# Two-layer graph network, one core: last tile's transfers in two pieces, weight loads behind the first stage's stores, two rows per partition, a semaphore per chunk

## The chip, the cores and the metric

The kernel runs on one NeuronCore of a Trainium2 chip. The metric is device time in microseconds (us), as the median of several executions. "Granted clock" is the share of full speed that TensorE's throttle let through, 1.00 being 2.4 GHz and 0.50 being 1.2 GHz.

## What is computed

Node features x are 6250 x 512 in fp32; there are 106250 edges with a source, a destination and a weight, sorted by destination. Two layers follow each other:

```python
h = jnp.maximum(_layernorm(x, axis=-1), 0.0)
x = x + segment_sum((h @ W0)[src] * edge_weight[:, None], dst)
h = jnp.maximum(_layernorm(x, axis=-1), 0.0)
x = x + relu(segment_sum((h @ W1)[src] * edge_weight[:, None], dst) + b)
```

The kernel gathers rows of h, sums them by destination, and multiplies the sums by W afterwards; that is the same sum in another order.

## The kernel before

**Names.** There are 49 tiles of 128 nodes (`TILES`); the last has `REST` = 106 rows. Edges are cut into 832 chunks of 128 (`CHUNKS`); 4 chunks (`GC`) make a group, 4 groups (`GB`) a block, so a layer has 52 blocks, 208 groups. `h_dram[l]` holds the normalised rows of layer l as two f16 halves (a value and its remainder), 1024 elements or 2 KB a row.

**First stage (to about 96 us).** 24 steps of two tiles, and the last tile alone. SP loads x (L256, 512 KB a step, the last tile L281), VectorE (DVE) takes moments (L790, L795, L800, L802), ScalarE (ACT) applies them (L504), DVE and GpSimd (POOL) form the remainder (L808, L814, L373), and SP stores to `h_dram[0]` (L261, the last tile L285). The weights `wmat` (two of 1 MB) are loaded at L287, into the same memory that the stage used for its rows, and SP then waits for all stores (L290) and loads the first tiles of x for the residual (L294). In the same stage the edge tables are turned, and a flag is worked out that selects the fast path.

**A layer.** POOL waits until `h_dram[l]` is whole (`h_ready`: the same store semaphores) and then runs over blocks and groups. For each group it waits for the sum of the group four back, since the 16 chunk buffers `rows` are used in turn, and issues four indirect DMAs (L451), each gathering 128 rows of 2 KB. All four add to one semaphore per group number, `s_rows[q]`. The indices of a block come from `idx_now`, copied by DVE (L946) a block ahead; the first copy of the first layer stands at the start of DVE's part for the fast path.

TensorE (PE) in `add_up` waits until all four chunks of a group have landed and multiplies each by a one-hot weight matrix `hot3` (8 matmuls of 128x512, L704). ACT copies the sum out (L602), PE folds it (`fold_up`, L715), DVE adds it into `aggT` (L959). DVE makes `hot3` in two steps, a comparison (L934) and a multiply (L939); the multiply for group g+4 waits for the sum of group g. Six blocks behind, a finished tile of 128 nodes is staged by ACT (L566), multiplied by W (`project`, L686, 8 matmul instructions), and finished by DVE (`finish_first`: L889, L891, L894, L897, L899, L904, L907; `finish_second`: L914, L920) with ACT between. SP stores h (L299), y (L304) or the output (L309), and loads the next tile (L294). At a layer's end the last three tiles are finished one after the other; the second layer's POOL then waits for all stores of `h_dram[1]`.

**What sets the order.** Each engine's program is written out by hand, and engines meet by semaphores only. SP issues in program order and a wait there holds everything behind it. The last tile's loads and stores use buffer number 2 and move 106 rows in one DMA.

Of the kernel before, what the change touches and what calls it, by code (L numbers as in the profile page):

```python
# [23 lines left out]
def gnn_kernel(nc, x, src, dst, edge_weight, w_first, w_second, bias, out):  # L24
# [37 lines left out]
    with ctx:  # L62
# [179 lines left out]
        def node_rows(ap, t):  # L242
            n0, n = whole(t)
            return ap[bass.ds(n0, n), :]


        @block.sync
        def _(sp):
            xg = x[0:STEPS * LN * P, :].rearrange("(s t p) d -> s p t d", t=LN, p=P)
            hg = h_dram[0][0:STEPS * LN * P, :].rearrange("(s t p) d -> s p t d", t=LN, p=P)  # L250

# [32 lines left out]
            sp.wait_ge(s_lnlo0, STEPS + 1)  # L284
            sp.dma_start(h_dram[0][N - REST:N, :], ln_pair[0:REST, 0, 0, :]).then_inc(s_lnst[0], 16)  # L285
            for l in range(2):
                sp.dma_start(wmat[:, l], wm[l].rearrange("(k p) d -> p k d", p=P)).then_inc(s_wld, 16)  # L287

            for b in range(XB):
                sp.wait_ge(s_lnst[b], ln_stored_all(b))  # L290

            def load(l, t, b):
                n0, n = whole(t)
                sp.dma_start(xt[0:n, b, :], node_rows(x if l == 0 else y_dram, t)).then_inc(s_ld[l][b], 16)  # L294

            def store_h(t, b):
                n0, n = whole(t)
                sp.wait_ge(s_lo, t + 1)
                sp.dma_start(node_rows(h_dram[1], t), pair[0:n, b, :]).then_inc(s_hst[b], 16)  # L299

            def store_y(t, b):
                n0, n = whole(t)
                sp.wait_ge(s_pair, START + t + 1)
                sp.dma_start(node_rows(y_dram, t), xt[0:n, b, :]).then_inc(s_yst[b], 16)  # L304

            def store_second(t, b):
                n0, n = whole(t)
                sp.wait_ge(s_out, t + 1)
                sp.dma_start(node_rows(out, t), out_t[0:n, b, :]).then_inc(s_ost[b], 16)  # L309

# [37 lines left out]
        def _(pool):  # L348
# [311 lines left out]
        def _(pe):  # L660
# [109 lines left out]
        def _(dve):  # L770
# [40 lines left out]
            def ln_high(b, k):  # L811

                dve.wait_ge(s_lnh1, k + 1)
                nc.vector.tensor_copy(ln_pair[:, b, 1, 0:D], ln_h[:, b, 1, :]).then_inc(s_lnhi, 1)  # L814

            def ahead_again():

# [126 lines left out]

            def stage_indices(l, bl, b):
                nc.vector.tensor_copy(idx_now[:, b, :], idxT[:, bass.ds(bl * BLOCK, BLOCK)]).then_inc(s_idx, 1)  # L946

            with dve.If(flag == 1):
                stage_indices(0, 0, 0)
                dve.wait_ge(s_zero, STEPS - XB)  # L950
                for k in range(AHEAD):
                    make_hot(0, k, k)
                for l in range(2):
# [8 lines left out]
                    def ending(t, step):  # L962

                        end = t == TILES - 1
                        finish(l, l * TILES + t, t % 2, 2 if end else t % 2, 16 if end else 16 * (t // 2 + 1),
                               None if end else 16 * (t // 2), (step,))
# [44 lines left out]
            with dve.Else():  # L1011
# [3 lines left out]
                for l in range(2):  # L1015
# [35 lines left out]
                    finish(l, l * TILES + TILES - 1, 0, 2, 16, None)  # L1051

# [20 lines left out]
```

## Time and profile before

| what | value |
|---|---|
| runs | 2293.68, 2295.85, 2299.18 us (median 2295.85) |
| profiled execution, given by its span | 2298.1 us |
| PE busy | 1712.9 us (75%) |
| POOL busy | 1701.0 us (74%) |
| DVE busy | 814.5 us (35%) |
| ACT busy | 469.6 us (20%) |
| mean granted clock | 0.872 |

The span runs from the first to the last instruction of the profiled execution, and the table has no other time for it. "Busy" of POOL here is nearly all time in the indirect DMA instruction L451, in which it writes the descriptors of a gather; "idle ended by issue" is time in which an engine waited for nothing that the profile can name. A chain of work lists what released what, back from the end.

### The profile page before, as it was taken

What the parts mean: (1) busy time and instruction counts of PE and PEld (TensorE: products, weight loads), DVE (VectorE), ACT (ScalarE), POOL (GpSimd) and SP (SyncE); (2) the same over time, 40 slices, a digit from 0 to 9 for tenths busy, and PEclk for the clock granted to TensorE, in tenths of its full rate; (3) what the DMA queues carried; (4) which work ended last, traced back from release to release, by engine and by line L of the source; (5) the groups of instructions that cost most, each with busy time, mean ns of one, the idle gap of its engine ahead of it and who ended that gap; (6) DMA issues with size and microseconds to landing.
All of it is one profiled execution on the core that took longest, in us unless ns stands there. A gap on an engine that the chain in (4) does not pass through costs nothing.

```text
span 2298.1 us, 27933 instructions
## 1 busy us (share of the span) xinstructions
PE 1712.9 (75%) x7465; PEld 968.0 (42%) x7465; DVE 814.5 (35%) x2020; ACT 469.6 (20%) x810; POOL 1701.0 (74%) x1727
## 2 busy tenths in 40 slices
PE   1177877887788777887766778877888888777787
PEld 0044444444444444444433444444444445444443
DVE  8522334433433344334442232333332333323332
ACT  7411122222221222122221111111111111111111
POOL 6677777777777777777737777777777777777774
PEclk9977899888987899888986787999887888889999
DMA  8877778777777777777757777777777777777775
GB/s 306 272 206 204 231 243 244 233 234 239 237 233 243 242 244 233 241 241 241 241 164 217 204 224 222 233 231 232 223 229 233 233 229 225 224 232 232 232 230 164
DMA packets 185265, 529.82 MB, mean 231 GB/s; under 512 B 31354, under 2 KB 33844, under 8 KB 185242
## 3 DMA queue, kind: packets, MB, share of 16 engines
q0 software_dynamic: 133120, 436.31, 65.3%
q1 hardware_dynamic: 52122, 93.25, 11.4%
q8 instruction: 8, 0.13, 0.0%
q14 instruction: 15, 0.12, 0.0%
HBM read 478.24 MB, written 51.20 MB: 230 GB/s over the span
## 4 chain that ended last, share of the span: by engine, by line
PE 31%; POOL 26%; issue 21%; DMA 16%; DVE 4%; ACT 1%; DVEq 1%; SPq 1%; POOLq 0%; ACTq 0%
POOL rows L451 26%; PE ps L704 17%; DMA rows<-h_dram,idx_now 15%; PE ps L686 8%; PE ps L715 5%; DMA scratch<-in_x_dram 1%; DVE stats L790 1%; DVE scratch L808 1%; DVE scratch L934 0%; DVEq L974 0%; DVE scratch L939 0%; DMA h_dram<-scratch 0%; ACT wmat L504 0%; ACT scratch L602 0%; DVE stats L891 0%
## 5 line engine op out<-in xcount | busy, mean ns | idle before, releaser
L451 POOL DMA_INDIRECT rows<-h_dram,idx_now x1664 | 1641.9, 987 | 544.2 <-issue 504.4
L704 PE MATMUL ps<-rows,scratch 128*128 128x512 f16 x3328 | 969.3, 444 | 511.9 <-DMA rows<-h_dram,idx_now 466.5
L704 PEld LDWEIGHTS ps<-rows,scratch 128*128 128x128 bf16 x3328 | 346.5, 112 | 1014.7 <-issue 716.2
L602 ACT ACTIVATE scratch<-ps 128x512 f32<-128x512 f32 x416 | 246.7, 593 | 1474.7 <-PE ps L704 1474.6
L715 PEld LDWEIGHTS ps<-fold,scratch 128*128 128x128 f32 x3328 | 483.8, 211 | 84.9 <-issue 26.6
L715 PE MATMUL ps<-fold,scratch 128*128 128x42 f32 x3328 | 450.6, 290 | 10.2 <-ACT scratch L602 10.2
L939 DVE TENSOR_TENSOR scratch<-scratch,w 128x504 bf16<-128x504 bf16 x419 | 287.2, 685 | 468.3 <-PE ps L704 406.0
L686 PE MATMUL ps<-wmat,scratch 128*128 128x512 f32 x752 | 383.1, 656 | 0.3 <-ACT scratch L566 0.3
L686 PEld LDWEIGHTS ps<-wmat,scratch 128*128 128x128 f32 x752 | 150.6, 211 | 158.2 <-issue 157.8
L889 DVE TENSOR_TENSOR scratch<-scratch,ps 128x512 f32<-128x512 f32 x49 | 33.7, 688 | 465.8 <-PE ps L686 465.8
L959 DVE TENSOR_TENSOR aggT<-aggT,ps 128x168 f32 x416 | 135.6, 326 | 120.2 <-PE ps L715 113.1
L934 DVE TENSOR_TENSOR scratch<-iota_w,relT 128x168 bf16<-128x168 bf16 x419 | 138.1, 330 | 45.7 <-issue 44.0
L914 DVE TENSOR_TENSOR scratch<-ps,scratch 128x512 f32<-128x512 f32 x49 | 33.9, 692 | 339.3 <-PE ps L686 339.3
L576 ACT ACTIVATE std<-mv,eps 128x1 f32<-128x1 f32 x49 | 14.4, 294 | 294.5 <-DVE mv L894 294.5
L566 ACT ACTIVATE scratch<-aggT 128x512 f32 (+1 forms) x94 | 58.5, 622 | 1.2 <-DVE aggT L959 1.2
L373 POOL TENSOR_TENSOR scratch<-wmat,scratch 128x512 f16<-128x512 f32 x24 | 27.8, 1159 | 28.1 <-DVE scratch L814 28.1
L584 ACT ACTIVATE scratch<-scratch,shift,rstd 128x512 f32<-128x512 f32 x49 | 39.9, 814 | 21.0 <-DVE shift L899 20.6
L504 ACT ACTIVATE wmat<-scratch,shift,rstd 128x512 f32<-128x512 f32 x49 | 39.4, 804 | 12.1 <-DVE shift L802 12.0
L585 ACT ACTIVATE scratch<-scratch,shift,rstd 128x512 f16<-128x512 f32 x49 | 39.2, 799 | 0.0
L904 DVE TENSOR_TENSOR scratch<-scratch 128x512 f16<-128x512 f32 x49 | 33.9, 692 | 8.4 <-ACT scratch L585 7.8
L891 DVE BATCH_NORM_STATS2 stats<-scratch 128x6 f32<-128x512 f32 x49 | 34.1, 695 | 1.7
L920 DVE SCALAR_TENSOR_TENSOR scratch<-scratch 128x512 f32<-128x512 f32 x49 | 33.6, 685 | 0.1
(68 smaller groups left out, 290.8 us busy)
## 6 DMA issues: line engine op xcount, KB each, us to landing
rows<-h_dram,idx_now POOLq DMA_INDIRECT x1664, 3.7
scratch<-in_x_dram SPq DMA_DIRECT2D x24, 512.0 KB, 5.0
h_dram<-scratch SPq DMA_DIRECT2D x24, 512.0 KB, 3.7
scratch<-in_x_dram SPq DMA_DIRECT2D x48, 256.0 KB, 4.4
h_dram<-scratch SPq DMA_DIRECT2D x48, 256.0 KB, 3.4
y_dram<-scratch SPq DMA_DIRECT2D x48, 256.0 KB, 4.6
scratch<-y_dram SPq DMA_DIRECT2D x48, 256.0 KB, 5.0
out_dram<-scratch SPq DMA_DIRECT2D x48, 256.0 KB, 3.6
```

Source lines behind the costliest of these rows:

```text
L451: pool.indirect_dma_start(out=rows[:, k, :], out_offset=None, in_=h_dram[l][:, :], in_offset=bass.IndirectOffsetOnAxis(ap=idx_now[:, m, k: ...
L504: ins = act.activation(o, ln_x[:, b, i, :], ACT.Relu, bias=shift[:, b, i:i + 1], scale=rstd[:, b, i:i + 1])
L566: act.activation(stage[:, b], aggT[:, :, bass.ds(t * P, P)], ACT.Copy).then_inc(s_stage, 1)
L584: act.activation(ht[:, b, :], xt[:, b, :], ACT.Relu, bias=shift[:, b, 0:1], scale=rstd[:, b, 0:1])
L585: act.activation(pair[:, b, 0:D], xt[:, b, :], ACT.Relu, bias=shift[:, b, 0:1], scale=rstd[:, b, 0:1]).then_inc(s_h, 1)
L602: act.activation(agg[:, q % 2, :], ps[:, q, :], ACT.Copy).then_inc(s_evac, 1)
L686: last = nc.tensor.matmul(ps[:, 6 + b, :], sums(k), wmat[:, l, k, :], start=(k == 0), stop=(k == KD - 1))
L704: last = nc.tensor.matmul(ps[:, q, :], hot3[:, q, c, :], rows[:, q * GC + c, part_ * D:(part_ + 1) * D], start=(c == 0 and part_ == 0), st ...
L715: last = nc.tensor.matmul(ps[:, 4 + q % 2, k * WIN:(k + 1) * WIN], agg[:, q % 2, k * P:(k + 1) * P], fold[:, :], start=True, stop=True)
L934: nc.vector.tensor_tensor(hot[:, q % 2], iota_w[:, :].unsqueeze(1).to_broadcast([P, GC, WIN]), relT[:, bass.ds(c, GC)].unsqueeze(2).to_bro ...
L939: nc.vector.tensor_tensor(hot3[:, q, :, 0:3 * WIN].rearrange("p c (a j) -> p c a j", a=3), hot[:, q % 2].unsqueeze(2).to_broadcast([P, GC, ...
L959: nc.vector.tensor_tensor(cols, cols, ps[:, 4 + q % 2, 0:KD * WIN].rearrange("p (k j) -> p k j", k=KD), ALU.add).then_inc(s_add, 1)
```

## The change

Four edits. (1) Every load and store of the last tile is cut into pieces of 96 and 10 rows, each with its own 16 counts on the semaphore; the counts waited for go up with it. (2) SP waits for the first stage's stores before it issues the weight loads, not after. (3) In the first stage a partition holds two consecutive rows of x and of h, so that a step's load is one run of 4 KB for each partition in place of two runs of 2 KB; which row lies in which partition changes, and the rows end at the same place in `h_dram[0]`. (4) There is a semaphore for each of the 16 chunk buffers, and PE waits for a chunk right ahead of its two matmuls. With (4) the first copy of the indices is moved from the start of the fast path into the first stage.

```diff
-        s_rows = [sem(f"rows_gathered{b}") for b in range(GB)]
+        s_rows = [sem(f"rows_gathered{k}") for k in range(BLOCK)]
...
-            return 16 * (1 if b == 2 else PAIRS)
+            return 16 * (2 if b == 2 else PAIRS)
 
         def ln_stored_all(b):
-            return 16 * (ROUNDS + (b == 0))
-
-        def whole(t):
-
-            return t * P, (REST if isinstance(t, int) and t == TILES - 1 else P)
+            return 16 * (ROUNDS + 2 * (b == 0))
+
+        def pieces(t):
+
+            if isinstance(t, int) and t == TILES - 1:
+                cut = REST // 16 * 16
+                return [(0, cut), (cut, REST - cut)]
+            return [(0, P)]
...
-            xg = x[0:STEPS * LN * P, :].rearrange("(s t p) d -> s p t d", t=LN, p=P)
-            hg = h_dram[0][0:STEPS * LN * P, :].rearrange("(s t p) d -> s p t d", t=LN, p=P)
+            xg = x[0:STEPS * LN * P, :].rearrange("(s p t) d -> s p t d", t=LN, p=P)
+            hg = h_dram[0][0:STEPS * LN * P, :].rearrange("(s p t) d -> s p t d", t=LN, p=P)
...
-            sp.dma_start(h_dram[0][N - REST:N, :], ln_pair[0:REST, 0, 0, :]).then_inc(s_lnst[0], 16)
+            for p0, n in pieces(TILES - 1):
+                sp.dma_start(node_rows(h_dram[0], TILES - 1, p0, n), ln_pair[p0:p0 + n, 0, 0, :]).then_inc(s_lnst[0], 16)
+
+            for b in range(XB):
+                sp.wait_ge(s_lnst[b], ln_stored_all(b))
             for l in range(2):
                 sp.dma_start(wmat[:, l], wm[l].rearrange("(k p) d -> p k d", p=P)).then_inc(s_wld, 16)
 
-            for b in range(XB):
-                sp.wait_ge(s_lnst[b], ln_stored_all(b))
-
             def load(l, t, b):
-                n0, n = whole(t)
-                sp.dma_start(xt[0:n, b, :], node_rows(x if l == 0 else y_dram, t)).then_inc(s_ld[l][b], 16)
+                for p0, n in pieces(t):
+                    sp.dma_start(xt[p0:p0 + n, b, :], node_rows(x if l == 0 else y_dram, t, p0, n)).then_inc(s_ld[l][b], 16)
...
-                                    ).then_inc(s_rows[q], 16)
+                                    ).then_inc(s_rows[k], 16)
...
-                        pe.wait_ge(s_rows[q], 16 * GC * (l * BLOCKS + bl + 1))
                         pe.wait_ge(s_hot3, START + g + 1)
                         pe.wait_ge(s_evac, START + g + 1 - GB)
                         for c in range(GC):
+                            pe.wait_ge(s_rows[q * GC + c], 16 * (l * BLOCKS + bl + 1))
...
             ahead_again()
+            stage_indices(0, 0, 0)
```

`store_h`, `store_y` and `store_second` are cut into pieces in the same way as `load`. The first load of the last tile in the first stage (L281) stays one DMA of 106 rows.

**SP at the end of the first stage.** Rows are DMA issues; `ln_pair_stored` are the semaphores of the stores to `h_dram[0]`. Before:

```order
L285 DMA h_dram<-scratch 106x1024 [waits ln_remainder_first_tile]
L287 DMA wmat<-in_L_gnn_weight_dram 128x4x512
L287 DMA wmat<-in_L_gnn_W_dram 128x4x512
L294 DMA scratch<-in_x_dram 128x512 [waits ln_pair_stored2,ln_pair_stored3,ln_pair_stored1,ln_pair_stored0]
L294 DMA scratch<-in_x_dram 128x512
```

and of the change:

```order
L288 DMA h_dram<-scratch 96x1024 [waits ln_remainder_first_tile]
L288 DMA h_dram<-scratch 10x1024
L293 DMA wmat<-in_L_gnn_weight_dram 128x4x512 [waits ln_pair_stored2,ln_pair_stored3,ln_pair_stored1,ln_pair_stored0]
L293 DMA wmat<-in_L_gnn_W_dram 128x4x512
L297 DMA scratch<-in_x_dram 128x512 x2
```

The wait for the stores has moved ahead of the two weight loads, and the store of 106 rows is two.

**PE in a group of the loop**, from `add_up` on, with the numbers of semaphores. Before:

```order
L700 REGISTER_ALU [waits rows_gathered1]
L701 REGISTER_ALU [waits weights_in_place]
L704 MATMUL ps<-rows,scratch 128x512 [waits sum_copied]
L704 MATMUL ps<-rows,scratch 128x512 x7
L713 REGISTER_ALU [waits sum_copied]
```

and of the change:

```order
L703 REGISTER_ALU [waits weights_in_place]
L707 MATMUL ps<-rows,scratch 128x512 [waits rows_gathered4,sum_copied]
L707 MATMUL ps<-rows,scratch 128x512
L707 MATMUL ps<-rows,scratch 128x512 [waits rows_gathered5]
L707 MATMUL ps<-rows,scratch 128x512
L707 MATMUL ps<-rows,scratch 128x512 [waits rows_gathered6]
L707 MATMUL ps<-rows,scratch 128x512
L707 MATMUL ps<-rows,scratch 128x512 [waits rows_gathered7]
L707 MATMUL ps<-rows,scratch 128x512
L716 REGISTER_ALU [waits sum_copied]
```

The one wait ahead of eight matmuls has become four, each ahead of two.

## Rows read from the trace of the kernel before

**Rows 1.** Page, parts 1 and 2: busy us; 40 slices of the span.
```profile
PE 1712.9 (75%) x7465; PEld 968.0 (42%) x7465; DVE 814.5 (35%) x2020; ACT 469.6 (20%) x810; POOL 1701.0 (74%) x1727
...
PEclk9977899888987899888986787999887888889999
```

**Rows 2.** Waits: who waited for whom, us in total, times, longest.
```profile
POOL rows L451 <- issue: 504.4, 1561, 28.9
PE ps L704 <- DMA rows<-h_dram,idx_now: 466.5, 179, 47.5
...
POOL rows L451 <- PE ps L704: 21.3, 70, 0.3
```

**Rows 3.** Line L451 alone: duration in ns; below, issue to landing.
```profile
L451 POOL DMA_INDIRECT rows<-h_dram,idx_now x1664: 945/949/1470, 97.3 to 2273.8; - x185
...
DMA to landing us min/median/max: 3.4/3.7/5.8
```

**Rows 4.** Windows of the two layers, line L451: stretch, POOL busy, granted clock, DMA.
```profile
97.30:1177.70 1080.40, 827.06 (x832) 0.87 0.79 236
1206.50:2274.80 1068.30, 814.86 (x832) 0.86 0.77 227
```

**Rows 5.** Timeline at two gathers: start, us, engine, line.
```profile
129.28 0.68 DVE L939 TENSOR_TENSOR scratch<-scratch,w 128x504 bf16<-128x504 bf16 x1 [5.28 <-PE ps L704]
129.37 1.43 POOL L451 DMA_INDIRECT rows<-h_dram,idx_now  x1 [0.30 <-PE ps L704]
...
1015.01 0.95 POOL L451 DMA_INDIRECT rows<-h_dram,idx_now  x1 [0.30 <-issue]
```

**Rows 6.** Page, part 5: the multiply that makes `hot3`.
```profile
L939 DVE TENSOR_TENSOR scratch<-scratch,w 128x504 bf16<-128x504 bf16 x419 | 287.2, 685 | 468.3 <-PE ps L704 406.0
```

**Rows 7.** Timeline, end of the first stage.
```profile
76.10 0.27 SPq L281 DMA_DIRECT2D scratch<-in_x_dram  x1
...
84.08 0.69 DVE L790 BATCH_NORM_STATS2 stats<-scratch 128x6 f32<-128x512 f32 x1 [0.88 <-DMA scratch<-in_x_dram]
...
84.52 3.45 SPq L261 DMA_DIRECT2D h_dram<-scratch  x2
...
88.25 0.26 SPq L285 DMA_DIRECT2D h_dram<-scratch  x1
...
93.64 0.68 DVE L939 TENSOR_TENSOR scratch<-scratch,w 128x504 bf16<-128x504 bf16 x1
...
96.11 1.15 SPq L294 DMA_DIRECT2D scratch<-in_x_dram  x3
...
97.32 1.12 POOL L451 DMA_INDIRECT rows<-h_dram,idx_now  x1 [8.73 <-DVE idx_now L946]
```

**Rows 8.** Page, part 6: the first stage's stores, KB each, median us to landing.
```profile
h_dram<-scratch SPq DMA_DIRECT2D x24, 512.0 KB, 3.7
```

**Rows 9.** Chain of work at the end of layer one: start, us, what.
```profile
1176.70 5.85 DMA rows<-h_dram,idx_now
1182.59 1.90 PE ps L704 x8
...
1198.74 6.69 DMA h_dram<-scratch
...
1206.57 0.95 POOL rows L451
```

**Rows 10.** Landing of the 128-row h store at 1197.07 (line L299, that stretch).
```profile
DMA to landing us min/median/max: 2.0/2.0/2.0
```

**Rows 11.** Windows, end of the kernel: us, busy of five engines, clock, DMA share, GB/s.
```profile
2278.00:2291.00 13.00, 10.81 (x40) 5.66 (x40) 4.03 (x7) 0.60 (x1) 0.00 (x0) 1.00 0.11 42
2293.00:2297.00 4.00, 0.00 (x0) 0.00 (x0) 0.00 (x0) 0.00 (x0) 0.00 (x0) 0.58 0.13 42
```

**Rows 12.** SP's waits, its wait at the end of the kernel.
```profile
SPq L344 <- DMA out_dram<-scratch: 6.4, 1, 6.4
```

**Rows 13.** Timeline of SP, the last output stores: start, us.
```profile
2282.00 9.26 SPq L309 DMA_DIRECT2D out_dram<-scratch  x3
```

**Rows 14.** Timeline: the first eight matmuls of L704.
```profile
107.25 3.59 PE L704 MATMUL ps<-rows,scratch 128*128 128x512 f16 x8 [47.51 <-DMA rows<-h_dram,idx_now]
```

More of the change, by code:

```diff
@@ L231, in stored_all, with node_rows @@
         def stored_all(b):
-            return 16 * (1 if b == 2 else PAIRS)
+            return 16 * (2 if b == 2 else PAIRS)
         def ln_stored_all(b):
-            return 16 * (ROUNDS + (b == 0))
-        def whole(t):
-            return t * P, (REST if isinstance(t, int) and t == TILES - 1 else P)
-        def node_rows(ap, t):
-            n0, n = whole(t)
-            return ap[bass.ds(n0, n), :]
+            return 16 * (ROUNDS + 2 * (b == 0))
[4 more added lines that the diff above has]
+            return [(0, P)]
+        def node_rows(ap, t, p0, n):
+            return ap[bass.ds(t * P + p0, n), :]
         @block.sync
         def _(sp):
-            xg = x[0:STEPS * LN * P, :].rearrange("(s t p) d -> s p t d", t=LN, p=P)
-            hg = h_dram[0][0:STEPS * LN * P, :].rearrange("(s t p) d -> s p t d", t=LN, p=P)
+            xg = x[0:STEPS * LN * P, :].rearrange("(s p t) d -> s p t d", t=LN, p=P)
+            hg = h_dram[0][0:STEPS * LN * P, :].rearrange("(s p t) d -> s p t d", t=LN, p=P)
             def step_of(ap, step):
@@ L284, in _ @@
             sp.wait_ge(s_lnlo0, STEPS + 1)
-            sp.dma_start(h_dram[0][N - REST:N, :], ln_pair[0:REST, 0, 0, :]).then_inc(s_lnst[0], 16)
+            for p0, n in pieces(TILES - 1):
+                sp.dma_start(node_rows(h_dram[0], TILES - 1, p0, n), ln_pair[p0:p0 + n, 0, 0, :]).then_inc(s_lnst[0], 16)
+            for b in range(XB):
+                sp.wait_ge(s_lnst[b], ln_stored_all(b))
             for l in range(2):
                 sp.dma_start(wmat[:, l], wm[l].rearrange("(k p) d -> p k d", p=P)).then_inc(s_wld, 16)
-            for b in range(XB):
-                sp.wait_ge(s_lnst[b], ln_stored_all(b))
             def load(l, t, b):
-                n0, n = whole(t)
-                sp.dma_start(xt[0:n, b, :], node_rows(x if l == 0 else y_dram, t)).then_inc(s_ld[l][b], 16)
+                for p0, n in pieces(t):
+                    sp.dma_start(xt[p0:p0 + n, b, :], node_rows(x if l == 0 else y_dram, t, p0, n)).then_inc(s_ld[l][b], 16)
             def store_h(t, b):
-                n0, n = whole(t)
                 sp.wait_ge(s_lo, t + 1)
-                sp.dma_start(node_rows(h_dram[1], t), pair[0:n, b, :]).then_inc(s_hst[b], 16)
+                for p0, n in pieces(t):
+                    sp.dma_start(node_rows(h_dram[1], t, p0, n), pair[p0:p0 + n, b, :]).then_inc(s_hst[b], 16)
             def store_y(t, b):
-                n0, n = whole(t)
                 sp.wait_ge(s_pair, START + t + 1)
-                sp.dma_start(node_rows(y_dram, t), xt[0:n, b, :]).then_inc(s_yst[b], 16)
+                for p0, n in pieces(t):
+                    sp.dma_start(node_rows(y_dram, t, p0, n), xt[p0:p0 + n, b, :]).then_inc(s_yst[b], 16)
             def store_second(t, b):
-                n0, n = whole(t)
                 sp.wait_ge(s_out, t + 1)
-                sp.dma_start(node_rows(out, t), out_t[0:n, b, :]).then_inc(s_ost[b], 16)
+                for p0, n in pieces(t):
+                    sp.dma_start(node_rows(out, t, p0, n), out_t[p0:p0 + n, b, :]).then_inc(s_ost[b], 16)
             for l in range(2):
@@ L814, in ln_high, with stage_indices @@
                 nc.vector.tensor_copy(ln_pair[:, b, 1, 0:D], ln_h[:, b, 1, :]).then_inc(s_lnhi, 1)
+            def stage_indices(l, bl, b):
+                nc.vector.tensor_copy(idx_now[:, b, :], idxT[:, bass.ds(bl * BLOCK, BLOCK)]).then_inc(s_idx, 1)
             def ahead_again():
@@ L943, in make_hot @@
                     ALU.mult).then_inc(s_hot3, 1)
-            def stage_indices(l, bl, b):
-                nc.vector.tensor_copy(idx_now[:, b, :], idxT[:, bass.ds(bl * BLOCK, BLOCK)]).then_inc(s_idx, 1)
             with dve.If(flag == 1):
-                stage_indices(0, 0, 0)
                 dve.wait_ge(s_zero, STEPS - XB)
@@ L964, in ending @@
                         end = t == TILES - 1
-                        finish(l, l * TILES + t, t % 2, 2 if end else t % 2, 16 if end else 16 * (t // 2 + 1),
+                        finish(l, l * TILES + t, t % 2, 2 if end else t % 2, 32 if end else 16 * (t // 2 + 1),
                                None if end else 16 * (t // 2), (step,))
@@ L1050, in _ @@
                             finish(l, l * TILES + 2 * j + b, b, b, 16 * (j + 1), 16 * j)
-                    finish(l, l * TILES + TILES - 1, 0, 2, 16, None)
+                    finish(l, l * TILES + TILES - 1, 0, 2, 32, None)
 _INS = ["x", "src", "dst", "edge_weight", "L0_gnn_weight", "L1_gnn_W", "L1_gnn_b"]
```

## The prediction

> **What bounds the kernel now.** The busy shares come first [rows 1]: PE and POOL are level at 75 and 74%, so neither share says which one sets the pace. The waits do [rows 2]. POOL's idle time in front of a gather is 504.4 us in 1561 pieces of which one is 28.9; the others are (504.4 - 28.9)/1560 = 0.305 us each, and where the profile names PE as the releaser it is 21.3/70 = 0.304, the same and never longer. So inside a layer POOL never waits for a buffer: the 0.305 us is the cost between two gathers. PE on the other hand stood 466.5 us for gathered rows. POOL's issuing is the bound, one gather per 0.949 + 0.305 = 1.254 us [rows 3].
>
> Over a layer [rows 4] 832 gathers take 1080.4 and 1068.3 us, while 832 x 1.254 is 1043. The rest, 37 and 25 us, is in gathers longer than 0.949: busy 827.1 + 814.9 - 1664 x 0.949 = 63 us together. The timeline shows what they are [rows 5]. At 129.37 a gather takes 1.43; DVE's multiply L939 began 0.09 us before it and ended at 129.96; the gather ends 0.84 after that. A gather at 1015.01 with no such instruction across its start takes 0.95. So a DVE instruction that reads two SBUF operands and lies across a gather's start holds the gather until it ends; the cost runs from 0 to about 0.5 us. 419 multiplies L939 are the main source [rows 6].
>
> So the end moves with three things only: when POOL starts a layer, how long its gathers are stretched, and the chain behind each layer's last gather.
>
> **The first stage's end.** The last tile's load is issued at 76.10 and DVE waits 0.88 us for it until 84.08 [rows 7]. This load (L281) is not cut by the diff, so that wait stays; 0. The 4 KB runs shorten the loads of a stage that DVE bounds; DVE's other waits for loads are small, and I take 0 (bounds: -2.8 to +1, since the whole wait for the first load, which starts near 1 us, can't be saved, and stores of another shape might land later). The index copy moved into DVE's part adds some 0.2 us there, beside a stage in which DVE is the bound: +0.2.
>
> The last store (L285, 106 rows) is issued at 88.25. SP passes its wait for the stores at 96.11, so it lands 7.8 us after issue, and POOL's first gather starts at 97.32, 1.2 us later [rows 7]. The profile names the index copy as POOL's releaser, but that copy ran at 92.2; the later event is the store. With the change the weights no longer share the DMA engines with it, and it is cut. What is then last is the 512 KB store just ahead of it, issued at about 87.6 (the second of the two issues that end at 84.52 + 3.45 = 87.97) and landing 3.7 later [rows 7, 8], 91.3; the two pieces, at 88.25 and 88.55, land by then too if they take the 2.0 us of a lone 128-row store [rows 10]. 91.3 + 1.2 = 92.5 against 97.3: **-4.8**. Bounds: 0, if the landing stays as it is, and -5.6, if all land 2.0 after the last issue (88.5 + 2.0 + 1.2 = 91.7). DVE's three prologue multiplies, one at 93.64 [rows 7], now lie beside the first gathers, which they did not: up to 3 x 0.5, I take **+0.5**. The weight loads start some 3 us later, and their first reader is a projection six blocks on, over 100 us away; nothing is on their path. Their 2 MB do slow the first gathers' landing, which PE waits for, but POOL is 16 buffers ahead.
>
> **Between the layers.** The chain [rows 9] goes over the last h store: ready at 1198.74, landed 6.69 later, first gather at 1206.57, that is 7.83 in all. A 128-row store issued 1.7 us earlier landed in 2.0 [rows 10]. The 106 rows are not more bytes, they are on fewer DMA engines: in the last 4 us of the kernel only the 106-row output store is in flight, and the DMA share is 0.13 of 16 engines, two engines [rows 11]. With the cut the second piece is issued 0.33 after the first and lands 2.0 later, 1201.1; POOL needed 1206.57 - 1205.43 = 1.14 from landing to gather: 1202.2. **-4.4** (bounds -4.8, the second piece free, and 0). The trace has no 10-row DMA; it is at most 10 rows on one engine, where 53 rows on each of two cost 4.7 us over the 128-row store, so under 1 us: 10/53 of 4.7 is 0.9.
>
> The page "DMA: Bandwidth & Descriptors" of the Trainium skill, section on why a DMA increments its semaphore by 16, says that a DMA takes the largest number up to 16 that divides its outer dimension: 2 engines for 106, 16 for 96, 10 for 10. By it the 10-row piece costs nothing beyond its issue and the sum stays as above; the share of 0.13 agrees with 2.
>
> **The last group of each layer.** PE began it when its last chunk landed and took 1.90 for eight matmuls; in the same part of the second layer the granted clock is 1.00 [rows 9, 11]. With a wait per chunk six of them are done before. The first eight of the kernel, after a long idle, cost 3.59 [rows 14], near twice as much, so at the lower of the two levels (0.50, 1.2 GHz). A matmul at half the clock adds its own full-speed time once: (3.59 - 1.90)/8 = 0.21. Six are 1.27, and the whole chain behind (fold, add, projection) comes forward with it: **-1.3** twice, -2.6. Bounds: 0 and -5.1, six at 0.42 twice.
>
> **The end.** The last output store is the third issue of L309, issued at 2291.0 (the three end at 2282.00 + 9.26 = 2291.26, and one takes some 0.3), and SP waits for it 6.4 us, to 2297.6 [rows 12, 13]. Cut in two: second issue at 2291.35, landed 2.0 later, 2293.4. **-4.2**, bounds -4.5 and 0.
>
> **Inside the layers.** More waits on PE add nothing to POOL: PE has 467 us of standing time [rows 2]. What can change is the stretch of gathers, because the multiply L939 is released by a group's sum, which comes earlier. The shift is six matmuls: 1.27 at the high clock, 2.54 at the low one. A gather's period is 1.254. Both shifts are within 0.03 of one and of two whole periods, so where PE was waiting for rows the multiply falls on the same place of a later gather, and the stretch stays. Where PE was late (behind a projection) the place moves by chance, to one as good or bad. I take **0**, with -10 and +8: a change of the mean per group by 0.02 us, in 416 groups, is 8.
>
> **Sum.** +0.2 - 4.8 + 0.5 - 4.4 - 2.6 - 4.2 + 0 = -15.3 us. The profiled span is 2298.1, so it would be 2282.8; it lies 2.25 above the median of the runs, 2295.85, from which the forecast is **2280.5**.
>
> **Rivals.**
> - *The multiply locks onto gather starts (slower).* L939 is 0.685 long [rows 6]. If the earlier sums put it just ahead of a gather's start and keep it there, since the gather it holds delays the next sum by as much, each of the 416 groups pays. Now all stretches are 63/416 = 0.15 a group. At 0.30 they are 125, 62 more: 2280.5 + 62 = 2342. It decides from (15.3 + 4.6)/416 = 0.048 us more a group on. For it: the arithmetic above is exact only where PE waits, and those cases (179 waits of PE) are under half of the groups; more groups will wait for rows now. Against: the shift is a whole number of periods at either clock. 4%. Between it and the forecast, stretches 11 to 20 us longer leave the kernel within 0.2% (4.6 us, about what a measurement can tell): 5%.
> - The page "SBUF — State Buffer" of the Trainium skill, section "Who interferes with whom", says that a DVE instruction with two SBUF inputs contends with a GpSimd instruction that reads SBUF, and also that its probe saw no DMA stalled by `tensor_tensor`. By the second, this rival would have no chance and the sum would stand. The trace sides with the first: 1.43 against 0.95 [rows 5].
> - *The stretch falls.* The same mechanism the other way: from 63 to 50 us or less, 2267 or so. 7%.
> - *The 106-row transfers are slow for another reason,* the last bytes to DRAM for instance, and cutting them gives nothing: without the 4.4 and 4.2, -6.7, 2289. The share of 0.13 speaks against it. 4%.
> - *The change does less than it says:* the weight loads never delayed the store at 88.25. Then -4.8 is still had, since the cut alone does it. No time of its own.
>
> **Numbers.** Forecast 80%, stretch falls 7%, transfers stay slow 4%, near no change 5%, slower 4%. Faster by over 0.2% is 80 + 7 + 4 = 91%. The range takes in the bounds of the stretch, -10 and +8, and the spread of the runs, some 2 us: 2269 to 2290.
>
> **What would show it.** First gather at 92 to 93 us. Gap between the layers' gathers, from the end of the last to the start of the first now 28.9, at 28.9 - 4.4 - 1.3 = 23.2. From the last issue of the output to the end under 3 us, now 7.1. PE's wait for gathered rows split in many more, shorter pieces, and a granted clock above 0.872, since PE's pauses are shorter. L451's busy time within 10 us of 1641.9. The prediction is wrong if L451's total rises by over 20 us, or if POOL's waits of 0.30 us named PE grow beyond that.

## The result and the profile after

| | before | after |
|---|---|---|
| median of 16 runs each | 2297.44 us (2293.27 to 2305.18) | 2290.47 us (2282.02 to 2295.41) |
| ratio | 1 | 0.9959 [0.9946, 0.9972] |
| profiled execution, span | 2298.1 us | 2280.8 us |
| granted clock of the profiled execution | 0.872 | 0.856 |

The change makes the kernel faster by 0.41%, 9.4 us by the ratio, which compares means (6.4 to 12.4), and 7.0 by the medians. The forecast was -15.3, at 2280.5 us in a range of 2269 to 2290. The ratio on the median that the forecast started from gives 2295.85 x 0.9959 = 2286.4; the measured median of 2290.47 lies at the upper edge of the range. The two profiled executions lie 17.3 apart, because the profile of after was taken of one of its fastest executions (2282.44 us as the runs are timed, 8.0 under its median) and that of before of one some 2 us over its median. One execution in the whole study, of the kernel with a fill further down, fell in a slow state, 2484.74 us at a granted clock of 0.603, and is left out of that kernel's figures. What follows has two halves. The profile says where 17.3 us went between these two executions. It can't say what lies between 2282 and the median, and for that the runs of the experiments are needed.

The page of after, parts 1 and 2, as [rows 1]:

```profile
PE 1811.4 (79%) x7465; PEld 955.8 (42%) x7465; DVE 814.4 (36%) x2020; ACT 468.8 (21%) x810; POOL 1700.1 (75%) x1727
...
PEclk9978788888888888888887788989889897889889
```

POOL is as busy as before. PE is busy 98.5 us more for the same 7465 matmuls, with a lower granted clock.

The waits of after (who waited for whom, us in total, times, longest), as [rows 2]; PEld is the loading of weights on PE, which now waits for a chunk as well:

```profile
PEld ps L707 <- DMA rows<-h_dram,idx_now: 685.9, 615, 40.5
POOL rows L454 <- issue: 499.0, 1551, 22.9
...
PE ps L707 <- DMA rows<-h_dram,idx_now: 393.8, 435, 40.4
...
POOL rows L454 <- PE ps L707: 26.5, 87, 0.3
```

PE's wait for gathered rows is 435 pieces where it was 179. POOL's waits are unchanged, one of 22.9 and the rest of 0.3. The two windows of the layers (stretch, POOL's busy time in L454, granted clock, DMA share, GB/s), as [rows 4]:

```profile
92.50:1175.27 1082.77, 829.43 (x832) 0.84 0.79 237
1198.20:2263.13 1064.93, 811.62 (x832) 0.86 0.76 228
```

The end of the first stage in the timeline of after (start, us, engine), as [rows 7]:

```profile
88.24 0.99 SPq L288 DMA_DIRECT2D h_dram<-scratch  x2
...
91.31 0.41 SPq L293 DMA_DIRECT2D wmat<-in_L_gnn_weight_dram  x1
...
91.88 0.68 DVE L946 TENSOR_TENSOR scratch<-scratch,w 128x504 bf16<-128x504 bf16 x1
...
92.52 1.28 POOL L454 DMA_INDIRECT rows<-h_dram,idx_now  x1 [3.94 <-issue]
```

SP gets past its wait and issues the weights at 91.31, and the first gather starts at 92.52, 4.28 after the store's issue where it was 9.07. It takes 1.28: a prologue multiply lies across its start. The first three gathers take 1.28, 1.20 and 1.03, together 0.5 more than the first three of before (1.12, 0.95 and 0.95).

The chain of work at the end of layer one of after (start, us, what), as [rows 9]:

```profile
1174.32 5.50 DMA rows<-h_dram,idx_now
...
1179.86 0.61 PE ps L707 x2
1180.47 1.79 PE ps L718 x16
...
1195.10 1.95 DMA h_dram<-scratch
...
1197.43 0.75 issue
1198.18 0.95 POOL rows L454
```

Two matmuls are left behind the last chunk where there were eight, 0.61 for 1.90. The store lands in 1.95 where it took 6.69. The gap between the layers' gathers is 22.9 for 28.9.

SP's timeline at the end of after, as [rows 13]:

```profile
2268.88 10.06 SPq L312 DMA_DIRECT2D out_dram<-scratch  x4
```

The last issue ends at 2278.94, 1.9 before the end of the span; it was 6.8.

With the gathers' own landmarks the 17.3 us are complete:

| stretch of the span | before | after | difference | forecast |
|---|---|---|---|---|
| start to first gather | 97.32 | 92.52 | -4.8 | -4.6 |
| first layer's gathers | 1080.3 | 1082.75 | +2.4 | +0.5 |
| gap to the second layer | 28.9 | 22.9 | -6.0 | -5.7 |
| second layer's gathers | 1068.15 | 1064.95 | -3.2 | 0 |
| last gather to end | 23.4 | 17.7 | -5.7 | -5.5 |
| span | 2298.1 | 2280.8 | -17.3 | -15.3 |

In this pair of executions each term with a landmark of its own came out within 0.3 us. The two layers' stretches, forecast at +0.5 together, moved by +2.4 and -3.2. The profiles of the other kernels, further down, show how much of this agreement belongs to this one execution.

### The profile page after: what moved, and what is told of

It reads as the page before. It is cut to its first block, busy times and chain, and to the rows that moved or that the text cites. A ratio compares the mean times of both kernels' runs of the same rounds, so it can differ in the third digit from the quotient of the medians.

```text
span 2280.8 us, 28039 instructions
## 1 busy us (share of the span) xinstructions
PE 1811.4 (79%) x7465; PEld 955.8 (42%) x7465; DVE 814.4 (36%) x2020; ACT 468.8 (21%) x810; POOL 1700.1 (75%) x1727
## 4 chain that ended last, share of the span: by engine, by line
POOL 31%; issue 24%; PE 22%; DMA 17%; DVE 3%; ACT 1%; DVEq 1%; POOLq 0%; SPq 0%; ACTq 0%
POOL rows L454 31%; DMA rows<-h_dram,idx_now 16%; PE ps L707 9%; PE ps L689 8%; PE ps L718 5%; DMA scratch<-in_x_dram 1%; DVE stats L793 1%; DVE scratch L811 1%; DVEq L977 0%; DVE scratch L941 0%; ACT wmat L507 0%; DVE idx_now L820 0%; DVE stats L898 0%; DVE scratch L896 0%; DMA h_dram<-scratch 0%
## 5 line engine op out<-in xcount | busy, mean ns | idle before, releaser
L454 POOL DMA_INDIRECT rows<-h_dram,idx_now x1664 | 1641.1, 986 | 533.5 <-issue 499.0
L707 PE MATMUL ps<-rows,scratch 128*128 128x512 f16 x3328 | 1000.6, 428 | 402.1 <-DMA rows<-h_dram,idx_now 393.8
L707 PEld LDWEIGHTS ps<-rows,scratch 128*128 128x128 bf16 x3328 | 303.2, 109 | 977.8 <-DMA rows<-h_dram,idx_now 685.9
L718 PEld LDWEIGHTS ps<-fold,scratch 128*128 128x128 f32 x3328 | 511.8, 222 | 83.5 <-issue 24.3
L718 PE MATMUL ps<-fold,scratch 128*128 128x42 f32 x3328 | 479.3, 302 | 9.0 <-ACT scratch L605 8.9
L689 PE MATMUL ps<-wmat,scratch 128*128 128x512 f32 x752 | 445.9, 748 | 0.3 <-ACT scratch L569 0.3
L689 PEld LDWEIGHTS ps<-wmat,scratch 128*128 128x128 f32 x752 | 176.7, 248 | 196.2 <-issue 195.8
L941 DVE TENSOR_TENSOR scratch<-iota_w,relT 128x168 bf16<-128x168 bf16 x419 | 138.2, 330 | 49.8 <-issue 48.5
L587 ACT ACTIVATE scratch<-scratch,shift,rstd 128x512 f32<-128x512 f32 x49 | 39.8, 813 | 20.9 <-DVE shift L906 20.6
L911 DVE TENSOR_TENSOR scratch<-scratch 128x512 f16<-128x512 f32 x49 | 33.9, 692 | 8.4 <-ACT scratch L588 7.8
L927 DVE SCALAR_TENSOR_TENSOR scratch<-scratch 128x512 f32<-128x512 f32 x49 | 33.5, 684 | 0.1
```

The costliest lines, as they stand in the source:

```text
L454: pool.indirect_dma_start(out=rows[:, k, :], out_offset=None, in_=h_dram[l][:, :], in_offset=bass.IndirectOffsetOnAxis(ap=idx_now[:, m, k: ...
L587: act.activation(ht[:, b, :], xt[:, b, :], ACT.Relu, bias=shift[:, b, 0:1], scale=rstd[:, b, 0:1])
L689: last = nc.tensor.matmul(ps[:, 6 + b, :], sums(k), wmat[:, l, k, :], start=(k == 0), stop=(k == KD - 1))
L707: last = nc.tensor.matmul(ps[:, q, :], hot3[:, q, c, :], rows[:, q * GC + c, part_ * D:(part_ + 1) * D], start=(c == 0 and part_ == 0), st ...
L718: last = nc.tensor.matmul(ps[:, 4 + q % 2, k * WIN:(k + 1) * WIN], agg[:, q % 2, k * P:(k + 1) * P], fold[:, :], start=True, stop=True)
L941: nc.vector.tensor_tensor(hot[:, q % 2], iota_w[:, :].unsqueeze(1).to_broadcast([P, GC, WIN]), relT[:, bass.ds(c, GC)].unsqueeze(2).to_bro ...
```

## The experiments

Two questions: which edit gives which term, and where the rest goes that the runs don't show. Theory A said that the semaphore per chunk costs some 7 us inside the layers, more than its 2.6 at their ends. Theory B said that it costs nothing there and the other terms are smaller than read. Theory C, later, was that the granted clock and not the stretch of gathers is what the semaphores cost.

**Without the semaphore per chunk.** The changed kernel, edit 4 taken back:

```diff
-                                    ).then_inc(s_rows[k], 16)
+                                    ).then_inc(s_rows[q], 16)
...
+                        pe.wait_ge(s_rows[q], 16 * GC * (l * BLOCKS + bl + 1))
...
-                            pe.wait_ge(s_rows[q * GC + c], 16 * (l * BLOCKS + bl + 1))
```

> The changed kernel with edit 4 taken back (one semaphore per group of four gathers, one wait ahead of eight matmuls); edits 1 to 3 stay. Theory A, that the semaphores per chunk shorten the two layer ends by 1.3 us each but lengthen the stretched gathers by about 9 us: this kernel is 12.7 us under the kernel before, so some 4 to 6 us faster than the changed kernel (2284 to 2286), with a granted clock back at about 0.87. Theory B, that the semaphores only shorten the ends: 2.6 us slower than the changed kernel, about 2293. Either way the first gather starts at 92.5 us and the gap between the layers is about 24 us.

Measured: 2283.36 us (2282.59 to 2286.71, 6 runs), ratio to before 0.9945 [0.993, 0.996], -12.6 us (9.2 to 16.1). The forecast's terms without those of edit 4 sum to -12.7. So the other three edits do, within that interval, what was worked out, and edit 4 takes 3.2 us back by the ratios, 7.1 by the medians. The intervals of the two ratios overlap; of the 16 runs of after, 11 are longer than the longest of these six. All six have a granted clock of 0.875 to 0.889, all 16 of after 0.842 to 0.856.

The first gather started at 93.5 for the expected 92.5. The chain at the end of layer one shows what edit 4 can save there:

```profile
1172.12 6.02 DMA rows<-h_dram,idx_now
...
1178.19 3.52 PE ps L707 x8
1181.71 1.79 PE ps L718 x16
```

Eight matmuls stand behind the last landing, here at the lower level, 3.52 against 0.61; the gap between the layers is 26.1 against 22.9. Of the 2.1 by which it misses the expected 24, 1.6 is the lower level (3.52 for the 1.90 of the kernel before).

**The semaphore per chunk alone,** on the kernel before, by the same lines the other way:

> The kernel before with edit 4 alone (a semaphore and a wait per chunk). Theory A: 2.6 us off the ends and about 9 us more stretch, so 4 to 8 us slower than the kernel before, at a granted clock near 0.85 where before has 0.87. Theory B: 2.6 us faster than before. First gather near 97.3 us in both.

Measured: 2298.19 us (2293.33 to 2303.83, 12 runs), 1.0001 [0.9989, 1.0013]. Neither number: the saving at the layers' ends is not seen, and the loss is no more than it (the interval is -2.5 to +3.0 us, where theory B had -2.6). The clock fell with the edit alone, 0.824 to 0.859. In its profile the projection at the end of layer one ran at the lower level:

```profile
1184.93 2.57 PE ps L715 x12
...
1188.01 9.22 PE ps L686 x16
```

The same 16 matmuls took 7.15 in the kernels before and after. There the lower clock lies on the path, at a price of 2.1 us in the projection alone; the granted clock was 0.50 from 1184 to 1187 and 0.77 from 1188 to 1197. The gap between the layers is 31.8 where before has 28.9.

**A shorter multiply, with and without the semaphores.** If what counts is a multiply across a gather's start, four multiplies of a quarter of the columns hold it for less. In the changed kernel:

```diff
+                for u in range(0, GC, 1):
+                    made = nc.vector.tensor_tensor(
+                        hot3[:, q, u:u + 1, 0:3 * WIN].rearrange("p c (a j) -> p c a j", a=3),
...
+                        ALU.mult)
+                made.then_inc(s_hot3, 1)
```

> The changed kernel with the multiply of a group's one-hot weights in four instructions of one chunk each in place of one of four chunks; the same products. If a gather is held by a DVE instruction with two SBUF operands across its start, a short one can hold it by a fifth at most: one instruction costs its length less 0.14 us at worst, squared and halved over the period of 1.25 us on average, 0.117 us for 0.68 us and next to nothing for 0.2 us. 416 x 0.117 is 49 us, so gathers' busy time falls from about 1641 to 1590 to 1600 us and the kernel to about 2240. If the long gathers have another cause (DMA rings that are full, the DRAM side), nothing changes but DVE's overhead: 2290.

Measured: 2257.3 us (2254.88 to 2261.01, 5 runs), 0.983 [0.9812, 0.9847]. In two parts instead of four:

> As e3, in two instructions of two chunks each, some 0.35 us long. By the hold of DVE two halves cost 2 x 0.21 x 0.21 / 2 / 1.25 = 0.035 us a group in place of 0.117: 34 us of the 49 go, about 2256. If the cause is another: 2290.

Measured: 2259.79 us (2255.55 to 2262.33, 5 runs), 0.9834 [0.9817, 0.9851]. The expected 2256 was missed by 4 us. And in four, without the semaphore per chunk:

> The kernel of e3 (multiply in four) with edit 4 taken back. Theory A, that the semaphores per chunk cost through the place of the long multiply on the gathers: with the short multiply that cost is gone and only the later layer ends are left, so this is 2.6 us slower than e3, about 2260. Theory C, that they cost through something else (the lower granted clock, more landing waits): it is about 7 us faster than e3, 2250.

Measured: 2259.35 us (2256.98 to 2260.41, 5 runs), 0.9834 [0.982, 0.9849]; clock 0.878 to 0.888. The page's group of the gathers in the first of the three, busy and mean ns of one:

```profile
L454 POOL DMA_INDIRECT rows<-h_dram,idx_now x1664 | 1610.7, 968 | 532.6 <-issue 507.1
```

against the changed kernel's

```profile
L454 POOL DMA_INDIRECT rows<-h_dram,idx_now x1664 | 1641.1, 986 | 533.5 <-issue 499.0
```

The stretch over 1664 x 0.949 = 1579 went from 62 to 32 us, and the runs followed with 33 by the medians (2290.47 - 2257.3), 30 by the ratios. Without the semaphores per chunk it went from 57 to 33 (gathers busy 1611.9), and the runs by 24 (2283.36 - 2259.35). That shows the mechanism: no other stretch of the span got shorter to match, and DVE even works 84 us more (898.3 for 814.4). The size was less than expected: 32 is left where 11 to 21 was worked out, and the kernel takes 2257.3 us for the expected 2240.

With the short multiply the semaphores are worth -2.1 us by the medians and -0.9 by the ratios; the two intervals overlap, so -2.6 and 0 both agree with it. What it does exclude is theory C's 2250, 7 us faster without them. The clock differs in these two kernels too (0.848 to 0.874 with the semaphores).

**The multiply later.** A fill of unused memory ahead of the multiply was to shift its place against the gathers by 0.4 and, with two fills, by 0.7 us.

```diff
+                nc.vector.memset(idle_w[:, 0:420], 0.0)
                 nc.vector.tensor_tensor(
                     hot3[:, q, :, 0:3 * WIN].rearrange("p c (a j) -> p c a j", a=3),
```

> The changed kernel with a fill of unused memory, some 0.41 us long and with no SBUF input, on DVE between the wait for the sum and the multiply. POOL and PE have the same work. Theory A: the multiply's place on the gathers moves by 0.4 us; shifting the 415 places counted in the changed kernel's trace by that gives 63 us of stretch by L946 in place of 48, so about 10 to 15 us slower than the changed kernel, 2302. A theory without the place gives no change, 2290, as DVE is busy 36%.

> As e6 with two fills, together some 0.7 us. Shifting the same places by 0.7 gives 30 us of stretch by the multiply in place of 48: about 15 us faster than the changed kernel, 2275, though each group has 0.7 us more work on DVE. Without the place: 2290.

Measured: 2355.01 us (2351.64 to 2362.63, 5 runs), 1.0255 [1.0237, 1.0273], and 2330.69 (2328.41 to 2338.07, 4 runs), 1.0145 [1.0127, 1.0163]. Both missed by over 50 us, and not by a place. The timeline of the first (start, us, engine; L942 compares, L948 multiplies):

```profile
1509.03 0.41 DVE L947 MEMSET scratch<- 128x420 f32 x1 [0.24 <-DVE scratch L942]
1509.13 1.65 POOL L455 DMA_INDIRECT rows<-h_dram,idx_now  x1 [0.30 <-issue]
1509.35 0.62 DVE L948 TENSOR_TENSOR scratch<-scratch,w 128x504 bf16<-128x504 bf16 x1
```

The fill lies across the gather's start; the multiply starts 0.22 behind that start, and yet the gather is held until the multiply ends at 1509.97, and ends 0.81 later. In the changed kernel, where DVE stands idle for 0.24 ahead of it, a multiply that starts behind a gather's start doesn't touch it:

```profile
1508.27 0.95 POOL L454 DMA_INDIRECT rows<-h_dram,idx_now  x1 [0.30 <-issue]
1508.47 0.68 DVE L946 TENSOR_TENSOR scratch<-scratch,w 128x504 bf16<-128x504 bf16 x1 [0.24 <-DVE scratch L941]
```

The multiplies of each trace (419; those further from a start are left out), sorted by their start against that of a gather, with the mean of that gather's time over 0.949:

| multiply starts, us from the gather's start | before | after | after, no chunk semaphores | with the 0.41 us fill |
|---|---|---|---|---|
| -0.7 to -0.5 | x97, 0.00 | x100, 0.01 | x108, 0.00 | x45, 0.01 |
| -0.5 to -0.3 | x66, 0.14 | x78, 0.14 | x73, 0.14 | x55, 0.14 |
| -0.3 to -0.1 | x60, 0.35 | x44, 0.36 | x43, 0.35 | x63, 0.29 |
| -0.1 to 0 | x28, 0.34 | x43, 0.34 | x30, 0.33 | x27, 0.43 |
| 0 to 0.3 | x119, 0.00 | x107, 0.00 | x120, 0.00 | x141, 0.60 |

Down the first three lines of each column the cost grows as the multiply reaches further past the start. In the fourth, of the 43 in the kernel after, the 31 that began 0.046 or more ahead held the gather by 0.45 to 0.51 and the 12 nearer ones not at all. The last line belongs to the kernel with the fill: 0.00 without it, 0.60 with it.

Two readings fit that line: the fill itself holds a gather, or the multiply right behind the fill does, and reaches back before its recorded start. The kernel with two fills (L947 and L948 fill, L949 multiplies) tells them apart:

```profile
1502.54 0.46 DVE L947 MEMSET scratch<- 128x480 f32 x1 [0.26 <-DVE scratch L942]
1502.92 0.95 POOL L455 DMA_INDIRECT rows<-h_dram,idx_now  x1 [0.30 <-issue]
...
1503.22 0.62 DVE L949 TENSOR_TENSOR scratch<-scratch,w 128x504 bf16<-128x504 bf16 x1
...
1524.60 0.46 DVE L947 MEMSET scratch<- 128x480 f32 x1 [0.25 <-DVE scratch L942]
...
1525.03 1.69 POOL L455 DMA_INDIRECT rows<-h_dram,idx_now  x1 [0.30 <-issue]
...
1525.29 0.62 DVE L949 TENSOR_TENSOR scratch<-scratch,w 128x504 bf16<-128x504 bf16 x1
```

Both gathers start under the first fill. The first, whose multiply starts 0.30 behind its start, takes 0.95; the second, with the multiply 0.26 behind, takes 1.69 and ends 0.81 after the multiply. So it is in the whole trace: 270 gathers started under a fill and no instruction with two SBUF inputs. Of the 147 whose multiply started more than 0.27 us later none was held; of the 123 with the multiply within 0.27 us all were. In the kernel with one fill it is 132 of 134 within 0.27 us, and 5 of 15 beyond, none of them beyond 0.304. The fill by itself holds nothing. What costs is a multiply that follows another DVE instruction without a pause: it holds gathers that started up to about 0.27 us ahead of it, which the multiply after a pause doesn't. Five gathers of the two traces were held with no fill across their start, three of them for 1.82 us with the multiply 0.39 behind; the trace doesn't say why. The experiment therefore didn't move the multiply alone, and what the place by itself is worth was not measured so.

The page "SBUF — State Buffer" of the Trainium skill, section "Who interferes with whom", says that a DVE instruction with at most one SBUF input, outside the modes that use both ports, doesn't contend with GpSimd. For the fill this trace agrees: 147 gathers of 147.

**All two-input instructions of DVE in parts.** On top of the multiply in four, without the semaphores per chunk, the compare (L941) in two and the three full-width ones of the tile work (L911, L914, L927) in four:

```diff
+                    for u in range(0, D, D // 4):
+                        low_part = nc.vector.tensor_tensor(pair[:, buf, D + u:D + u + D // 4],
...
+                for u in range(0, GC, 2):
+                    same = nc.vector.tensor_tensor(
```

> The kernel of e5 with DVE's other instructions of two SBUF inputs cut too: the remainder L911, the residual sums L914 and L927 in four of 128 columns, the comparison L941 in two. By the hold of DVE the rest of the stretch goes: e3 has gathers busy 1610.7 us where 1664 x 0.949 is 1579, so at best 32 us and, with a little left, 20 to 28 us under e5: about 2235. If those instructions don't hold gathers: as e5.

Measured: 2247.15 us (2245.03 to 2252.26, 5 runs), 0.9782 [0.9767, 0.9796]. 12 under the multiply alone, half of what was expected, and the stretch in the one profile fell by 5 only, from 33 to 28 us. Parts that follow each other closely can prolong a hold: the parts of the multiply held a gather by 0.17 at most, but the two halves of the compare by up to 0.71 and the parts of the residual sum (L917 here) by up to 1.00, where the whole instructions of the kernel after held one by 0.16 and 0.51.

**The same with the semaphores per chunk:**

> The kernel of e8 with the semaphores per chunk: all DVE instructions of two SBUF inputs are short, so the semaphores give their 2.6 us at the layer ends and cost nothing: 2244 to 2246. If their cost is not in the long instructions: 2250 or more.

Measured: 2245.4 us (2245.04 to 2248.78, 5 runs), 0.9784 [0.9769, 0.9799]. By the medians 1.8 under the one without, by the ratios the same. Its group of gathers:

```profile
L454 POOL DMA_INDIRECT rows<-h_dram,idx_now x1664 | 1600.4, 962 | 538.6 <-issue 475.8
```

A stretch of 21 us is left of 62, 10 less than with the multiply alone in parts (32), and the runs follow with 12 (2257.3 - 2245.4). With the kernel above it is the fastest of the study, 2.2% under before, and that is not from the change but from what the change's prediction found.

**The first three edits one at a time,** one run each. Edit 1 alone (the cut into 96 and 10 rows; the first index copy stays in the first stage):

> The kernel before with edit 1 alone (last tile in 96 and 10 rows); the weight loads stay ahead of SP's wait, the first stage's rows and the semaphores as before. If the cut cures the 106-row transfers: gap between the layers 28.9 - 4.4 = 24.5 us, last output issue to the end of the span some 3 us. First gather: 92.5 to 93 if the weight loads don't delay the pieces, 95 or later if their 2 MB on the same DMA engines do. If the transfers were slow for another reason: 28.9, 7.1 and 97.3 as before.

Measured: 2286.09 us. The issue of the store and the first gather in its timeline:

```profile
90.39 1.11 SPq L288 DMA_DIRECT2D h_dram<-scratch  x2
...
94.85 1.12 POOL L454 DMA_INDIRECT rows<-h_dram,idx_now  x1 [4.12 <-issue]
```

4.46 us from issue to gather; before 9.07, after 4.28. (The whole stage ran some 2 us later in this execution, so the gather itself misses the expected 92.5 to 93.) The gap between the layers is 25.9 for the expected 24.5, with the last eight matmuls at the lower level, 3.4 us; and the end of SP's last issues (2272.74 + 10.08 = 2282.82) lies 1.7 before the span's end. So the cut gives all three DMA terms by itself.

Edit 2 alone, the weight loads behind the stores:

```diff
-            for l in range(2):
-                sp.dma_start(wmat[:, l], wm[l].rearrange("(k p) d -> p k d", p=P)).then_inc(s_wld, 16)
             for b in range(XB):
                 sp.wait_ge(s_lnst[b], ln_stored_all(b))
+            for l in range(2):
+                sp.dma_start(wmat[:, l], wm[l].rearrange("(k p) d -> p k d", p=P)).then_inc(s_wld, 16)
```

> The kernel before with edit 2 alone. If two DMA engines were what made the 106-row store slow, it still takes the 6.7 us of the one between the layers: 88.5 + 6.7 + 1.2, first gather at 96 to 96.5; the other two landmarks as before. If the weights were what delayed it: 92 to 93.

Measured: 2299.13 us. Its timeline:

```profile
87.90 0.26 SPq L285 DMA_DIRECT2D h_dram<-scratch  x1
...
96.77 1.12 POOL L450 DMA_INDIRECT rows<-h_dram,idx_now  x1 [8.53 <-DVE idx_now L945]
```

8.87 us for 9.07. The weight loads cost the 106-row store some 0.2 us, no more. Its gap between the layers is 33.6: the 16 matmuls of the projection took 9.84, at a granted clock of 0.72, and this kernel has no edit 4.

Edit 3 alone, two consecutive rows per partition:

```diff
-            xg = x[0:STEPS * LN * P, :].rearrange("(s t p) d -> s p t d", t=LN, p=P)
+            xg = x[0:STEPS * LN * P, :].rearrange("(s p t) d -> s p t d", t=LN, p=P)
```

(and `hg` likewise).

> The kernel before with edit 3 alone. The stage is bounded by DVE: the last store is issued at 88.2 to 88.3 as before and the first gather starts at 97.3. If loads of 4 KB runs helped the stage, the last store's issue comes forward by up to 2.8 us, the whole of DVE's wait for the first load.

Measured: 2295.96 us. The store of 106 rows is issued at 87.47, in the kernels that keep the old layout at 88.25 (before), 87.90 (edit 2) and 90.39 (edit 1), with the new one at 88.24 (after). The spread between executions is larger than any effect, and the gather starts 8.99 after the issue. Nothing is to be seen of this edit.

## Why the prediction was right, and where not

**What bounds the kernel** held in every run. POOL's waits stayed at 0.3 us a gather, and the time followed the sum of the gathers: -33 us for 30 us less stretch with the multiply in four, and -24 for 24 without the semaphores per chunk.

**The DMA terms** (-4.8, -4.4, -4.2) came out as -4.8 at the first gather, 6.69 to 1.95 at the last h store, and 6.8 to 1.9 at the end. The one run with edit 1 alone shows that the cut does all of it. The text had said that the cut alone gives the -4.8; with the weight loads moved and no cut it is 0.2. The rival of 106 rows being slow for another reason is out.

**The prologue multiplies** beside the first gathers: +0.5, as taken. **Edit 3:** nothing seen, 0 taken, by one run.

**The last group of each layer** (-1.3 twice) is 1.90 to 0.61 in one chain, and that profile is a favourable one. The ends of all profiled kernels with edit 1, in us, with the time of the projection's last 16 matmuls, where 7.1 is the upper level of the clock all through:

| kernel | edit 4 | gap between the layers | its 16 matmuls | last gather to end | its 16 matmuls |
|---|---|---|---|---|---|
| after | yes | 22.9 | 7.1 | 17.7 | 7.1 |
| multiply in four | yes | 22.5 | 7.1 | 21.2 | 9.7 |
| multiply in two | yes | 28.0 | 9.5 | 19.6 | 8.8 |
| all in parts | yes | 28.4 | 9.8 | 18.2 | 7.1 |
| one fill | yes | 26.8 | 10.1 | 17.9 | 7.1 |
| two fills | yes | 25.7 | 9.0 | 20.9 | 10.0 |
| without the semaphores | no | 26.1 | 7.1 | 19.1 | 7.1 |
| multiply in four | no | 23.9 | 7.1 | 23.7 | 9.7 |
| all in parts | no | 24.1 | 7.1 | 19.6 | 7.1 |
| edit 1 alone | no | 25.9 | 7.1 | 18.9 | 7.1 |

One of them, from the chain of all in parts with edit 4 (start, us, what); the granted clock was 0.50 from 1156 to 1159 and 0.71 from 1160 to 1169:

```profile
1154.92 1.04 PE ps L707 x2
1155.96 3.29 PE ps L718 x16
1159.75 9.81 PE ps L689 x16
```

With edit 4 the two ends together take 45.0 us in the mean, without it 45.3: -0.3 in place of -2.6. Counting the profiles without edit 1 too, the last projection ran partly at the lower level in 8 of 14 ends with edit 4 and in 2 of 14 without. So the six matmuls are saved, and the level that the prediction took as given behind them is not always there.

**The step that failed is edit 4's, -2.6 at the ends and "I take 0" for the stretch.** The sum of all terms is -15.3 and the ratio gives -9.4; the three other edits alone give -12.6 where -12.7 was worked out. Edit 4 was worth +3.2 (ratios) to +7.1 us (medians) on top of them, and 0 (-2.5 to +3.0) on the kernel before, in place of -2.6. The value -2.6 missed the lower level at the ends, which the table shows. The argument for 0 was that a shift of six matmuls is a whole number of gather periods. It would hold if a group's sum simply came one fixed amount earlier. But each pair of matmuls now waits for its own landing, which differs from gather to gather (3.4 to 6.9 us after issue in the trace of after), and where PE has fallen behind the shift is another again. The bound of +8 for this term covered the loss, and the value 0 in its middle was an argument from two coincidences of numbers.

How much the stretch adds is not settled. Its total is 61.9 and 62.3 us in the two profiles with edit 4 and the long multiply, and 56.9 to 62.8, mean 59.6, in the five without edit 4 (before, edits 1 to 3, and each of them alone). Of it, what ends with a multiply is 42.1 and 47.8 against 35.9 to 43.0, mean 38.6. That points the expected way, but two profiles with five can't show it. Added up as an estimate, -0.3 at the ends and +2.5 in the stretch make some +2 us for edit 4, between the 0 and the +3.2 of the ratios. The profiled execution of after had both ends at the upper level and is 8 us under the median; whether its slower executions had the lower level there, as the table would suggest, no trace shows.

**Wrong was the granted clock,** "above 0.872, since PE's pauses are shorter". It fell, to 0.842 to 0.856, with edit 4 alone as well, while it was 0.875 to 0.889 with the other three edits alone and 0.853 to 0.892 in 17 runs of before. Shorter pauses in greater number went with a lower clock. Inside the layers it cost nothing that the traces show, because PE had standing time left: its busy time rose by 98.5 us and its wait for rows before matmuls fell by 72.7, while POOL's waits stayed. At the layers' ends, where PE is the path, it did cost.

**The slower rival** had a mechanism that exists but did not set in: nowhere near the 0.048 us a group from which it decides. Even if the whole of edit 4's loss were stretch, 3.2 to 7.1 us and the missed 2.6 are 0.014 to 0.023 a group. Nor did the multiplies gather on the starts: 88 lay within the 0.3 us ahead of one before, 87 after, 73 with the semaphores taken back, 104 with them alone. The probe that saw no DMA stalled by `tensor_tensor`, cited there from the page "SBUF — State Buffer" of the Trainium skill, section "Who interferes with whom", is not what this kernel shows: the multiply in four took 24 to 30 us off the gathers.

## What to carry to other kernels

A transfer whose rows don't spread over the DMA engines costs most where nothing follows it: cut it into a piece that spreads and a remainder, and look for it at stage ends before anywhere else. Where GpSimd issues gathers and bounds the kernel, ask of each DVE instruction how long it can lie across a gather's start; cutting the longest into parts gave 24 to 33 us here, about twice what the whole change was worked out to give. A saving behind a chain's last wait counts only if the clock holds through the rest of that chain, so look at the chain in more than one profile. A term that depends on where two unsynchronised engines meet should get a range and not a value from arithmetic on periods.

## What the hardware did that was not expected

- A gather with no DVE instruction of two SBUF inputs across its start took 0.94 to 0.96 us in all 1289 cases in the trace of after. With a long one across it, it ended 0.84 [rows 5] or 0.81 after that instruction; a multiply that began less than 0.046 ahead of the gather held nothing.
- An fp32 fill of 128 x 480 with no multiply within 0.27 us held none of 147 gathers. A multiply that follows a fill without a pause holds gathers that started up to 0.27 us ahead of it, and a gather then took up to 1.77 us.
- PE's granted clock went down from 0.875 to 0.889 (without the semaphore per chunk) to 0.842 to 0.856 (after) when the same matmuls waited in more, shorter pieces.
